# ScalarE scales the down product's block scales, and VectorE splits them later in the pair

### What does this kernel compute?

```python
def fp4_quant_dequant(x):                       # blocks of 16 along the last dim
    scale = jnp.maximum(jnp.max(jnp.abs(xb), axis=-1, keepdims=True) / 6.0, 1e-12)
    idx = jnp.searchsorted(_MID, jnp.abs(xb / scale))
    return _GRID[idx] * jnp.sign(xb) * scale
def fp4_linear(x, w):
    return einsum('bsk,nk->bsn', fp4_quant_dequant(x), fp4_quant_dequant(w))
h = silu(fp4_linear(x, w_gate)) * fp4_linear(x, w_up)     # 704 wide
ffn = fp4_linear(h, w_down)                               # 256 wide
x = x + 0.5 * ffn(layernorm(x)); x = x + attention(layernorm(x)); x = x + 0.5 * ffn(layernorm(x))
```

### What was edited?

For pairs 2 to 30 of both feed-forwards, and pairs 0 and 1 of the second, `hsp = hs * hin` is made by two ScalarE activations of 44 columns, each with one column of `hin` as its scale, in place of one VectorE instruction of 88. ScalarE does it in the next pair's list, between the cells and the codes of the odd tile. In `dve_pair`, VectorE's order changes too: the first split step comes behind the next tile's maximum and the residual addition, the rounding of the odd tile's codes ahead of the second split step, and the next tile's scales ahead of the third.

```diff
+        def scales_on_act(gp):
+            return not isinstance(gp, int) or 2 <= gp % NP < NP - 1 or gp in (NP, NP + 1)
+
+        def act_h_sp(gp):
+            if scales_on_act(gp):
+                nc.scalar.wait_ge(h_in, gp + 1)
+                for u in range(2):
+                    i = nc.scalar.activation(hsp[:, u * HB:(u + 1) * HB], hs[u], ACT.Identity, scale=hin[:, u:u + 1])
+                i.then_inc(h_sp, 1)
...
             if start != 0:
                 act_h_n(a - 1, 1)
+                act_h_sp(gp - 1)
             if x4:
                 act_x_mean(gp + 4, p + 4, odd)
             if start != 0:
                 act_h_c(a - 1, 1)
...
             dve_h_inv(gp)
-            dve_h_sp(gp)
+            if not scales_on_act(gp):
+                dve_h_sp(gp)
             if x3:
                 dve_x_rin(gp + 3)
-            dve_h_sd(gp, x3)
             if not end:
                 dve_h_amax(a + 2, 0)
             res_part(1)
             if adds:
                 dve_last_add(TB - 1)
+            dve_h_sd(gp, x3)
+            if not end:
+                dve_h_g(a + 1, 1)
             dve_h_sh(gp, x3)
             if not end:
-                dve_h_g(a + 1, 1)
+                dve_h_s(a + 2, 0)
             dve_h_sl(gp, x3)
-            if not end:
-                dve_h_s(a + 2, 0)
             dve_h_q(gp, 0, before[1])
```

More of the change, by code:

```diff
@@ L1143, in macaron_block_kernel, with of_two @@
         V = nc.vector
+        def of_two(v):
+            return v.rearrange("p (u b) -> p u b", u=2)
         def dve_x_amax(q):
@@ L1230, in dve_h_rin @@
             V.reciprocal(hri[u], hs[u]).then_inc(h_rin, 1)
-        def of_two(v):
-            return v.rearrange("p (u b) -> p u b", u=2)
         def dve_h_max(gp):
```

### What did one profiled run look like?

The page is one execution under the profiler, slowest core; times in us unless marked ns, Lnnn a source line. Parts: engine busy times, 40 slices in busy tenths (PEclk is TensorE's granted clock), DMA queues, the critical chain, the costliest instruction groups (busy, mean ns, idle before and its releaser), DMA issues.

```text
span 1182.7 us, 23593 instructions
## 1 busy us (share of the span) xinstructions
PE 1148.3 (97%) x7703; PEld 750.4 (63%) x7703; DVE 973.3 (82%) x2637; ACT 789.7 (67%) x1547; POOL 533.8 (45%) x534
## 2 busy tenths in 40 slices
PE   3899999999999999999999999999999999999998
PEld 2456666666666666776676667666666666666666
DVE  7999999999999775576548655663899999999996
ACT  6988888888866355445535443765678878888862
POOL 2454444454452245434444444444355545555531
PEclk9999999999999999999999999999999999999999
DMA  7666555655653565656475655656265556557555
GB/s 188 135 115 119 115 114 110 127 119 115 128 101 72 109 117 104 125 100 119 92 122 117 109 101 119 112 101 110 55 107 123 109 108 124 118 110 125 115 110 136
DMA packets 463596, 134.68 MB, mean 114 GB/s; under 512 B 442129, under 2 KB 462737, under 8 KB 463505
## 3 DMA queue, kind: packets, MB, share of 16 engines
q1 hardware_dynamic: 462416, 132.54, 58.4%
q10 hardware_dynamic: 1088, 1.05, 0.3%
HBM read 11.34 MB, written 8.39 MB: 17 GB/s over the span
## 4 chain that ended last, share of the span: by engine, by line
PE 61%; DVE 3%; issue 2%; ACT 1%; DMA 1%; POOL 1%; DVEq 0%; POOLq 0%; ACTq 0%
PE ps L2023 18%; PE ps L2070 13%; PE ps L2058 13%; PE ps L1980 11%; PE ps L2036 3%; PE ps L2043 3%; DMA arena<-arena 1%; DVE arena L1499 1%; POOL arena L683 0%; DVE arena L1486 0%; ACT arena L972 0%; PE ps L1971 0%; ACT arena L964 0%; DVE arena L1468 0%; DVE ps L1497 0%
## 5 line engine op out<-in xcount | busy, mean ns | idle before, releaser
L2023 PE MATMUL ps<-wguT,arena 128*128 128x512 f16 (+1 forms) x2304 | 476.9, 361 | 7.6 <-DVE arena L1217 3.5
L2023 PEld LDWEIGHTS ps<-wguT,arena 128*128 128x128 f16 x2304 | 224.8, 98 | 228.0 <-DMA wguT<-arena 3.9
L648 POOL TENSOR_TENSOR arena<-arena 128x704 f32<-128x704 f32 x128 | 193.4, 1511 | 206.7 <-DVE arena L1230 206.6
L1980 PE MATMUL ps<-wdT,arena 128*128 128x256 f16 x2176 | 257.7, 273 | 4.5 <-DMA arena<-arena 3.1
L1980 PEld LDWEIGHTS ps<-wdT,arena 128*128 128x128 f16 x2176 | 212.2, 98 | 44.1 <-DVE x_sb L1297 4.0
L683 POOL TENSOR_TENSOR arena<-arena 128x128 f16<-128x128 f32 (+7 forms) x64 | 143.9, 2248 | 207.4 <-ACT arena L972 115.5
L981 ACT ACTIVATE arena<-ps,arena,cst 128x128 f16<-128x128 f32 (+7 forms) x64 | 80.5, 1258 | 171.7 <-DVE arena L1504 171.6
L2070 PE MATMUL ps<-arena 128*128 128x256 f16 x1632 | 188.5, 273 | 0.3 <-DVE x_sb L1517 0.3
L2058 PE MATMUL ps<-arena 128*128 128x512 f16 (+3 forms) x960 | 187.1, 347 | 1.1 <-ACT arena L972 1.1
L2070 PEld LDWEIGHTS ps<-arena 128*128 128x128 f16 x1632 | 159.0, 98 | 24.6 <-DVE x_sb L1517 0.4
L859 ACT ACTIVATE arena<-arena 128x704 int16<-128x704 f32 x128 | 100.3, 784 | 83.7 <-POOL arena L648 83.4
(11 more groups left out here) (133 smaller groups left out, 1333.0 us busy)
## 6 DMA issues: line engine op xcount, KB each, us to landing
out_dram<-x_sb SPq DMA_DIRECT2D x32, 256.0 KB, 2.7
x_sb<-in_L_attn_x_dram SPq DMA_DIRECT2D x30, 256.0 KB, 3.4
arena<-arena SPq DMA_TRANSPOSE x385, 3.5
arena<-arena SPq DMA_DIRECT2D x8, 256.0 KB, 2.6
arena<-arena SPq DMA_DIRECT2D x4, 512.0 KB, 3.0
arena<-in_L_ffn_w_down_dram SPq DMA_DIRECT2D x1, 704.0 KB, 7.3
arena<-in_L_ffn_w_up_dram SPq DMA_DIRECT2D x1, 640.0 KB, 6.1
x_sb<-in_L_attn_x_dram ACTq DMA_DIRECT2D x2, 256.0 KB, 6.3
```

What stands on the lines that cost most here:

```text
L648: g.tensor_tensor(hy[u].rearrange("p (j b) -> p b j", j=BL), h[u].rearrange("p (b j) -> p b j", j=BL), hri[u].unsqueeze(2).to_broadcast([P ...
L1980: i = nc.tensor.matmul(ps_dn[w % 2], hT[w][:, c * P:(c + 1) * P], wdT[:, k:k + FT + 2:FT + 1, :], start=(s == 0), stop=(s == len(DOWN_STEP ...
L2023: i = nc.tensor.matmul(psf[:, 1536 * u + lo:1536 * u + hi], xv[:, u, xl, kt, :], wguT[:, wl, lo // P:hi // P, kt, :], start=(s == 0), stop ...
```

### How fast was the old version?

| | before |
|---|---|
| median of 3 | 1184.36 us (1184.22 to 1184.41) |
| profiled execution, its time and span | 1184.46 us, 1182.7 us |
| busy TensorE, VectorE, ScalarE, GpSimd | 1148.3, 973.3, 789.7, 533.8 us |
| first feed-forward, 100 to 200 us: TensorE, VectorE, ScalarE | 99.60, 95.12, 82.02 us |
| first feed-forward, 200 to 300 us | 99.29, 96.80, 82.66 us |
| second feed-forward, 1000 to 1100 us | 100.00, 98.72, 81.80 us |
| last stretch, 1150 to 1183 us | 29.05, 22.06, 9.31 us |
| granted TensorE clock, all stretches | 1.00 |

### Did it help?

Change in run time: +1.4%.

The kernel with the change takes 1201.05 us (1200.66 to 1201.81, 4 runs), against 1184.29 us beside it: a ratio of 1.0142, 95% interval 1.0125 to 1.016. That is 16.8 us slower; the forecast was no change.

What follows compares the result with a forecast made beforehand. The prediction took TensorE to bound both feed-forwards, at 10.84 us a pair. From 1184.36 us it summed 0 us for about 60 pairs and minus 0.4 for edges to 1184.0 us, within 1182.2 to 1186.5.

Steps and rivals of the forecast that it cites:

- TensorE bounds the feed-forwards: Both feed-forwards: TensorE is busy for all 100.00 of 100 us in the second; 0 us change for about 60 pairs.
- Two activations cost ScalarE about 0.4 us: ScalarE, between the odd tile's cells and codes: each at most 0.29 us; codes end near 907.9 instead of 907.48.
- ScalarE has 0.82 us idle behind its codes and takes the delay in: ScalarE's list in a pair: 0.82 us idle right behind the codes absorbs the two activations' some 0.4 us.
- VectorE waits some 0.8 us for the codes: VectorE's rounding of the odd tile's codes: reached near 907.1 in the new order, it waits some 0.8 us.
- VectorE comes out 0.5 us later than before: VectorE, after the wait and three small steps behind the rounding: about 0.5 us later than before.
- That meets 0.5 us of slack at the next scales: VectorE's next scales, lasting 0.77 us until GpSimd's product ends against 0.18 elsewhere: some 0.5 us absorbed in each pair, barely.
- The way to the other side: VectorE's round 0.1 us over TensorE's: 5.5 us over some 55 pairs, less 1.6 slack, 1188.3 us; slower chance 0.15.
- The earlier residual addition may save some tenths: Residual addition about 0.4 us earlier: a few tenths in the first feed-forward, perhaps as much at its end; minus 0.4 for edges.
- The last 33 us hang on down products: Kernel's end: the last 33 us depend on down products; no separate term in the sum.

### Why was the prediction wrong?

The main cause: the change puts ScalarE's two small activations into a ring of VectorE, GpSimd and ScalarE that goes once around per pair of tiles, and with them the ring is longer than the pair took before. The ring runs from VectorE's reciprocals for the odd tile through GpSimd's product, ScalarE's cells and codes, and VectorE's rounding to the next reciprocals. With the change a turn took 11.06 us in a pair from the middle of the second feed-forward, against the 10.84 us of TensorE's matmuls, and 11.51 in one of the first, against 10.83 before. With only ScalarE's codes moved ahead of two unrelated activations, and all of the change's work in place, the kernel took 1182.5 us instead of 1201.05; the kernel before with that same move took 1184.4, no change. One more activation of 0.23 us in the ring cost another 12.0 us.

- *TensorE bounds the feed-forwards, and no matmul is taken away, so nothing is to be gained in the middle.* That nothing was to be gained held: the best kernel tried was 1.8 us faster. But TensorE was not alone at the bound. In the second feed-forward it was busy for 100.00 of 100 us before; in the first, from 194 to 248 us, it was busy for 54.00 of 54 us and VectorE for 53.48.
- *Two activations cost ScalarE about 0.4 us.* This held: 0.44 us from the first to the next instruction (961.67 to 962.11). The Trainium skill, "ScalarE: Activation LUTs", section "What ACT_TABLE_LOAD costs", gives an activation with one pointer operand as 280 ns plus 0.833 ns a column, and an overlap of 93 ns between neighbours; by it 44 columns are an estimated 317 ns. The trace agrees: 316 ns is the median of 120 such activations.
- *ScalarE has 0.82 us idle behind its codes and takes the delay in.* As a fact about ScalarE's list in the kernel before this was right, and it was beside the point: the idle time lay behind the codes, where it shields only ScalarE's later work, while VectorE waits for the codes themselves. In the change the idle time was gone.
- *VectorE waits some 0.8 us for the codes.* This held: 0.75 us on average, 38.1 us in 51 waits.
- *VectorE comes out 0.5 us later than before.* This is the term that was mis-sized. Counted from its making of the even tile's h (904.15 before, 959.88 after), the multiplication of codes by scales began 4.02 us later before and 4.78 after: 0.76 us. The rounding began 0.43 us later (3.84 instead of 3.41), and the new order puts three small steps behind it instead of two: 0.94 us from rounding to multiplication against 0.61. The prediction named the three steps, but its 0.5 us leaves only 0.1 for what the third adds, 0.33.
- *That meets 0.5 us of slack at the next scales, held up by GpSimd, so it is absorbed in each pair, barely.* This is the step that failed most. The slack was read from one pair of the second feed-forward and taken for all of some 60. There it was real and of the right size: the time from scales to multiplication shrank from 0.57 to 0.11 us, by 0.46; the delay of 0.76 was still larger, and a turn grew from 10.84 to 11.08 us on average of four pairs. But the kernel before had this hold-up in 16 pairs in a row and a few others only. In the first feed-forward, from 62 to 373 us, the scales never took over 0.22 us, there was nothing to absorb the delay, and between 194 and 336 us ten of thirteen pairs took 0.68 to 0.70 us longer. A delay that isn't absorbed in a turn is carried into the next.
- *The way to the other side: the wait makes VectorE's round longer by 0.1 us, 1188.3 us.* That was the mechanism that came true, priced too low. Up to 860 us, which is the first feed-forward and the attention, the kernel lost 10.5 us. The next 15 pairs, where the hold-up was, lost 3.4 us. The ten behind them, mostly without it, lost 4.9: four of them had taken 10.33 us on average before and took 10.80. The last four pairs gave back 2.2. The prediction had found the margin to be nil and still gave this branch 15 in 100.
- *The earlier residual addition may save some tenths.* In the change this can't be seen under the loss. The new order without ScalarE's scaling took 3 us more than the kernel before, all in the first feed-forward, so there the order's earlier residual addition did not pay for the longer stretch behind the rounding. A gain at the end can be seen, the 2.2 us of the last four pairs; its cause was not tried.
- *The last 33 us hang on down products.* The last down products still end the kernel; nothing of the loss was found to lie there.

The two parts of the change do not add up. The new order alone cost 3 us, ScalarE's scaling alone in the old order 31 us, both together 17 us: in the old order VectorE's first split step waits for ScalarE, 0.69 us in the pair looked at, with the next maximum and the residual addition behind it. The order was a remedy for that wait, and moved the ring to the codes. Once the ring leads, what stands in it does add up: one and the same pair late in the second feed-forward (from 1073.63 us before), whose scales were not held up before, took 10.18 us before the change, 10.42 with the new order alone, 10.87 with the whole change, 11.08 with a third activation, 10.63 with one split step moved ahead of the rounding, and 10.14 with the codes made first. In the first feed-forward VectorE's list has two instructions more in a pair, statistics for the attention (0.75 us from 221.31 us before), and the pair that took 11.51 us there stands beside the 10.87 here; how much of the difference they make was not tried.

### What carries over to other kernels?

A saturated engine is a floor for the time and no promise: beside it stand the rings of the other engines, and one whose slack is smaller than the work moved into it sets the pace from then on. Slack that was read in one pair is the slack of that pair: look for it in every stage before multiplying (here 16 pairs had it in full, and nearly all of the first feed-forward had none). When work moves to an engine that is idle at times, sum the ring through its new place, wait by wait and back to the same instruction of the next round, and ask of each idle gap whether it lies ahead of the result that the others wait for or behind it. If the work must go there, put it, or something else that nobody waits for, behind that result: here the swap of two independent pieces in ScalarE's list turned 1201.05 into 1182.5 us.

### What did the runs show of the hardware?

A VectorE instruction can last until GpSimd's running one ends. The scales (128x44, f32) take 0.18 us alone. Before the change they started at 900.61 and lasted 0.77 us, until 901.38, while GpSimd's product ran from 899.83 to 901.33; with the new order alone they ended at 958.73 and GpSimd at 958.68. This is no single case: before the change the scales met that product of 1.5 us in 21 pairs, lasted 0.47 to 0.90 us, and ended 0.03 to 0.09 us behind it in each. With ScalarE's scaling in VectorE's old order, the first split step, which has two inputs in SBUF, met another GpSimd product: it lasted 0.59 us instead of 0.22 and ended at 959.94, GpSimd at 959.81. The same happened in nearly all of that kernel's pairs, with an end 0.12 to 0.14 us behind GpSimd's. The Trainium skill, "SBUF — State Buffer", section "🔬 SBUF: two separate sides", states that the two engines share a port pair as an exclusive lock, held for a whole instruction, against VectorE's 2-port modes and, where GpSimd reads SBUF too, its instructions with two SBUF inputs. The traces agree in these places; which mode the scales run in they do not show, and no run here moved GpSimd's product alone to show it as the cause. They also have a case that was not held up: at 224.37 us before the change the scales took 0.19 us while a GpSimd instruction over two columns was recorded from 224.10 to 224.80. The effect has two sides: the hold-up was the slack that absorbed 0.46 us in the change, and in the kernel with ScalarE's scaling and the old order it was a cost of its own.
